# Input normalisation shared by two engines, gate transposes moved ahead of the products, four expert row buffers, and the combine sum on the tensor engine

**Profile.** How to read it: one execution, slowest core, us unless ns; L and a number is a source line. 1 busy time by engine, 2 the same in 40 slices (tenths; PEclk the granted TensorE clock), 3 DMA queues, 4 the chain that set the end, 5 groups by cost and what they waited for, 6 DMA issues and landing times. The chain is left out here.

```text
span 2283.8 us, 40233 instructions
## 1 busy us (share of the span) xinstructions
PE 1966.1 (86%) x12414; PEld 1620.9 (71%) x12414; DVE 1147.7 (50%) x2701; ACT 1078.2 (47%) x1868; POOL 478.8 (21%) x411
## 2 busy tenths in 40 slices
PE   1579999999999999689999999995525999999950
PEld 1467777777777777578888888884415988889840
DVE  6666767767777676442222222223556333333348
ACT  0357777777777777542222222223613333333334
POOL 5660000000000000000000000001330666666644
PEclk9989999999999999899999999997957999999985
DMA  3333111111111111332222222213775888888868
GB/s 97 81 99 119 66 51 65 63 60 57 63 65 51 63 65 52 114 112 82 83 82 83 82 83 82 84 63 113 214 223 151 210 202 205 206 206 208 202 172 259
DMA packets 162470, 264.90 MB, mean 116 GB/s; under 512 B 21342, under 2 KB 113884, under 8 KB 162228
## 3 DMA queue, kind: packets, MB, share of 16 engines
q1 hardware_dynamic: 136988, 220.03, 28.7%
q0 software_dynamic: 25056, 40.61, 10.8%
q10 hardware_dynamic: 312, 2.92, 0.4%
HBM read 175.71 MB, written 94.22 MB: 118 GB/s over the span
## 5 line engine op out<-in xcount | busy, mean ns | idle before, releaser
L683 PE MATMUL sum_ps_b<-h,counts 128*128 128x512 f32 x2401 | 653.1, 408 | 0.0
L1166 PE MATMUL sum_ps_p<-h,wide 128*128 128x512 f32 x2401 | 559.5, 393 | 8.5 <-DVE wide L1100 8.5
L1166 PEld LDWEIGHTS sum_ps_p<-h,wide 128*128 128x128 f32 x2401 | 449.1, 189 | 100.8 <-DVE wide L1100 8.9
L683 PEld LDWEIGHTS sum_ps_b<-h,counts 128*128 128x128 f32 x2401 | 423.0, 189 | 71.7
L706 ACT ACTIVATE counts<-group_ps 128x784 fp32r<-128x784 f32 x392 | 323.5, 825 | 201.5 <-PE group_ps L674 201.4
L1248 POOL MEMSET gate_w_sb<- 128x256 f32 x1 | 0.3, 306 | 1405.1 <-POOLq L332 1405.1
L636 DVE TENSOR_TENSOR lo_onehot<-iota,loT 128x1024 bf16<-128x1024 f16 x392 | 267.8, 683 | 0.0
L674 PEld LDWEIGHTS group_ps<-key_onehot,lo_onehot 128*128 128x128 bf16 x3136 | 176.8, 116 | 101.1 <-issue 84.4
L674 PE MATMUL group_ps<-key_onehot,lo_onehot 128*128 128x98 bf16 x3136 | 227.3, 215 | 5.7 <-DVE lo_onehot L636 5.7
L630 DVE TENSOR_TENSOR key_onehot<-key_table,keyT 128x784 bf16<-128x784 f16 x392 | 218.2, 557 | 2.1 <-PE group_ps L674 1.1
L1726 PE MATMUL ye_ps<-ew,hidT 128*128 x912 | 215.6, 379 | 0.0
(11 more groups left out here) (244 smaller groups left out, 2151.7 us busy)
## 6 DMA issues: line engine op xcount, KB each, us to landing
expert_w<-in_L_ffn_w SPq DMA_DIRECT2D x114, 512.0 KB, 4.5
counts<-count_bytes SPq DMA_DIRECT2D x49, 784.0 KB, 3.3
bytes_in<-counts SPq DMA_DIRECT2D x49, 784.0 KB, 4.3
y_parts<-moe_sums SPq DMA_DIRECT2D x48, 256.0 KB, 3.3
ew<-in_L_ffn_w SPq DMA_DIRECT2D x4, 2048.0 KB, 17.8
moe_sums<-zero_row POOLq DMA_DIRECT2D x1, 6784.0 KB, 22.6
z_t<-zt_b SPq DMA_DIRECT2D x49, 128.0 KB, 1.7
zt_in<-z_t SPq DMA_DIRECT2D x49, 128.0 KB, 2.2
```

Of the source, the lines that this page charges most:

```text
L683: last = pe.matmul(s.sum_ps[1 - r][:], counts[1 - r][:, h, :], m.h[:, h, :, :].rearrange("p a d -> p (a d)"), start=(h == 0), stop=(h == N ...
L1166: last = pe.matmul(s.sum_ps[r][:], counts[r][:, h, :], m.h[:, h, :, :].rearrange("p a d -> p (a d)"), start=(h == 0), stop=(h == NT - 1))
```

**Starting point.**

| What | Value |
|---|---|
| Profiled execution: its own time, and its span | 2285.55 us, 2283.8 us |
| Busy share of the span: TensorE, VectorE, ScalarE, GpSimd | 86%, 50%, 47%, 21% |
| Input stage, about 84 to 160 us: one pair | 2.60 us |
| Input stage: GpSimd normalisation, 49 tiles (L430) | 59.3 us, 1218 ns each |
| Gate stage, about 1575 to 1675 us: one pair | 3.65 us |
| Expert stage, about 1759 to 2206 us: an undisturbed tile | 3.72 us |
| Combine stage, about 2208 to 2284 us: one pair | 2.59 us |
| Combine: the sums on VectorE, 24 full pairs (L1845) | 21.9 us, 914 ns each |
| Whole run: mean rate of the DMA queues | 116 GB/s |

**Computes.**

```python
def gcn_conv(z, W, b, row, col, n):                 # n = 6250 nodes, 206,250 edges with the loops
    deg = segment_sum(ones, col, n)
    dis = where(deg > 0, rsqrt(deg), 0.0)
    h = z @ W                                       # 256 -> 256
    return segment_sum(h[row] * (dis[row] * dis[col])[:, None], col, n) + b

def gnn(x, edges, ...):
    z = batchnorm(relu(gcn_conv(x, W0, b0, ...)), g0, bt0)
    return batchnorm(relu(gcn_conv(z, W1, b1, ...)), g1, bt1)

def ffn(x, ...):                                    # 16 experts, 256 -> 512 -> 256, top 2
    vals, idx = top_k(x @ gate_w + gate_b, 2)
    w = softmax(vals)
    expert_out = relu(x @ w1 + b1) @ w2 + b2        # only the two chosen experts are used
    y = x + sum_k(w[k] * expert_out[idx[k]])
    return layernorm(y) * gamma + beta

x = x + gnn(layernorm(x), edges, ...)
out = x + ffn(layernorm(x), ...)
```

**Change tried.** Input stage: GpSimd normalises the first tile of a pair only, and ScalarE the second, with a shift that VectorE computes; the reciprocal and what follows it run two pairs behind the statistics, and the row ring has six buffers. Gate stage: TensorE's transposes of a pair stand ahead of the products of the pair before it. Expert stage: four row buffers, three gathers ahead. Combine stage: TensorE sums the two accumulators by two products with the identity into PSUM, and VectorE and ScalarE read the sum there.

```diff
 def input_stage(nc, m, x, w0):
-    RING, LHS = 4, 3
+    RING, LHS, MV = 6, 3, 4
...
                     pool.wait_ge(s_rstd, b + 1)
-                    for t in range(tiles_of(b)):
-                        last = pool.tensor_scalar(xs[b % RING][:, t, :], xs[b % RING][:, t, :], mv[b % 3][:, t, 0:1], rstd[b % 3][:, t:t + 1],
-                                                  ALU.subtract, ALU.mult)
-                    last.then_inc(s_xn, 1)
+                    pool.tensor_scalar(xs[b % RING][:, 0, :], xs[b % RING][:, 0, :], mv[b % MV][:, 0, 0:1], rstd[b % 3][:, 0:1],
+                                       ALU.subtract, ALU.mult).then_inc(s_xn, 1)
...
-                    if 1 <= b <= NB:
-                        a = b - 1
+                    if 2 <= b < NB + 2:
+                        a = b - 2
                         dve.wait_ge(s_root, a + 1)
...
+                        dve.scalar_tensor_tensor(out=shift[a % 3][:], in0=mv[a % MV][:, 1, 0:1], scalar=-1.0, in1=rstd[a % 3][:, 1:2],
+                                                 op0=ALU.mult, op1=ALU.mult).then_inc(s_shift, 1)
...
+                        act.wait_ge(s_shift, a + 1)
+                        act.activation(xs[a % RING][:, 1, :], xs[a % RING][:, 1, :], ACT.Identity, bias=shift[a % 3][:],
+                                       scale=rstd[a % 3][:, 1:2]).then_inc(s_xna, 1)
...
 def gate_stage (TensorE's loop)
                     if b + 2 < NB:
                         back(b + 2)
-                    if b >= 2:
-                        (products of pair b - 2)
                     if 1 <= b <= NB:
                         (transposes of pair b - 1)
+                    if b >= 2:
+                        (products of pair b - 2)
...
 def expert_stage(nc, m, ew1, eb2):
-    XE, YE, WE = 2, 3, 3
+    XE, YE, WE = 4, 3, 3
...
-                gather(0)
+                for t in range(XE - 1):
+                    gather(t)
                 for t in range(MT + 3):
-                    if t + 1 < MT:
-                        gather(t + 1)
+                    if t + XE - 1 < MT:
+                        gather(t + XE - 1)
...
 def combine_stage(nc, m, gamma, out):
-        total = sb("y_sum", [P, 2, D], 3)
+        total = [ctx.enter_context(nc.psum_tensor(f"y_sum{i}", [P, 2, D], F32)) for i in range(3)]
...
-                        dve.wait_ge(s_in[b % RING], 32 * (b // RING + 1))
-                        wait(dve, s_norm, b - 2)
-                        dve.tensor_tensor(total[b % 3][:, 0:n, :], y[b % RING][:, 0, 0:n, :], y[b % RING][:, 1, 0:n, :], ALU.add).then_inc(s_y, 1)
...
+            @block.tensor
+            def _(pe):
+                for b in range(NB):
+                    n = tiles_of(b)
+                    pe.wait_ge(s_in[b % RING], 32 * (b // RING + 1))
+                    wait(pe, s_norm, b - 2)
+                    for k in range(2):
+                        last = pe.matmul(total[b % 3][:, 0:n, :].rearrange("p t d -> p (t d)"), m.ident[:],
+                                         y[b % RING][:, k, 0:n, :].rearrange("p t d -> p (t d)"), start=(k == 0), stop=(k == 1))
+                    last.then_inc(s_y, 1)
```

More of the change, by code:

```diff
@@ L383, in row_tiles, with second @@
     return store[2 * b * P:(2 * b + n) * P, :].rearrange("(t p) d -> p t d", p=P)
+def second(b):
+    return min(b, NT // 2)
 def input_stage(nc, m, x, w0):
-    RING, LHS = 4, 3
+    RING, LHS, MV = 6, 3, 4
     with ExitStack() as ctx:
@@ L397, in input_stage @@
         w = ctx.enter_context(nc.sbuf_tensor("w0_sb", [P, 2, D], F32))
-        st, mv, root, rstd = sb("ln0_stats", [P, 2, 6], 2), sb("ln0_mv", [P, 2, 2], 3), sb("ln0_root", [P, 2], 2), sb("ln0_rstd", [P, 2], 3)
+        st, mv, root, rstd = sb("ln0_stats", [P, 2, 6], 2), sb("ln0_mv", [P, 2, 2], MV), sb("ln0_root", [P, 2], 3), sb("ln0_rstd", [P, 2], 3)
+        shift = sb("ln0_shift", [P, 1], 3)
         pt = [ctx.enter_context(nc.psum_tensor(f"xt_ps{i}", [P, 512], F32)) for i in range(2)]
@@ L401, in input_stage @@
         s_x = [sem(f"x_in{i}") for i in range(RING)]
-        s_w, s_st, s_mv, s_root, s_rstd, s_xn, s_tr, s_zero, s_lhs, s_h = (sem(n) for n in (
-            "w0_in", "ln0_stats_ready", "ln0_mv_ready", "ln0_root_ready", "ln0_rstd_ready", "xn_ready", "xt_ready", "x_tail_zeroed",
-            "lhs0_ready", "h0_ready"))
+        s_w, s_st, s_mv, s_root, s_rstd, s_shift, s_xn, s_xna, s_tr, s_zero, s_lhs, s_h = (sem(n) for n in (
+            "w0_in", "ln0_stats_ready", "ln0_mv_ready", "ln0_root_ready", "ln0_rstd_ready", "ln0_shift_ready", "xn_ready", "xn_by_scalar",
+            "xt_ready", "x_tail_zeroed", "lhs0_ready", "h0_ready"))
         s.hi, s.split = sem("h0_hi_ready"), sem("h0_split")
@@ L428, in _ @@
                     pool.wait_ge(s_rstd, b + 1)
-                    for t in range(tiles_of(b)):
-                        last = pool.tensor_scalar(xs[b % RING][:, t, :], xs[b % RING][:, t, :], mv[b % 3][:, t, 0:1], rstd[b % 3][:, t:t + 1],
-                                                  ALU.subtract, ALU.mult)
-                    last.then_inc(s_xn, 1)
+                    pool.tensor_scalar(xs[b % RING][:, 0, :], xs[b % RING][:, 0, :], mv[b % MV][:, 0, 0:1], rstd[b % 3][:, 0:1],
+                                       ALU.subtract, ALU.mult).then_inc(s_xn, 1)
             @block.vector
             def _(dve):
-                for r in range(3):
+                for r in range(MV):
                     dve.memset(mv[r][:], 1.0)
-                for b in range(NB + 5):
+                for b in range(NB + 6):
                     if b == NB - 1:
@@ L441, in _ @@
                         dve.memset(xs[b % RING][96:P, 0, :], 0.0).then_inc(s_zero, 1)
-                    if 1 <= b <= NB:
-                        a = b - 1
+                    if 2 <= b < NB + 2:
+                        a = b - 2
                         dve.wait_ge(s_root, a + 1)
                         wait(dve, s_xn, a - 2)
-                        dve.reciprocal(rstd[a % 3][:], root[a % 2][:]).then_inc(s_rstd, 1)
+                        wait(dve, s_xna, second(a - 2))
+                        dve.reciprocal(rstd[a % 3][:], root[a % 3][:]).then_inc(s_rstd, 1)
                     if b < NB:
@@ L452, in _ @@
                         last.then_inc(s_st, 1)
-                    if b >= 5:
-                        a = b - 5
+                    if 2 <= b < NB + 2 and tiles_of(b - 2) == 2:
+                        a = b - 2
+                        dve.wait_ge(s_rstd, a + 1)
+                        dve.scalar_tensor_tensor(out=shift[a % 3][:], in0=mv[a % MV][:, 1, 0:1], scalar=-1.0, in1=rstd[a % 3][:, 1:2],
+                                                 op0=ALU.mult, op1=ALU.mult).then_inc(s_shift, 1)
+                    if b >= 6:
+                        a = b - 6
                         dve.wait_ge(s.hi, min(2 * a + 2, NT))
@@ L459, in _ @@
                         dve.wait_ge(s_st, b + 1)
-                        wait(dve, s_root, b - 2)
-                        wait(dve, s_xn, b - 2)
+                        wait(dve, s_root, b - MV + 1)
+                        wait(dve, s_xn, b - MV + 1)
+                        wait(dve, s_shift, second(b - MV + 1))
                         for t in range(tiles_of(b)):
-                            last = dve.bn_aggr(mv[b % 3][:, t, :], st[b % 2][:, t, :])
+                            last = dve.bn_aggr(mv[b % MV][:, t, :], st[b % 2][:, t, :])
                         last.then_inc(s_mv, 1)
@@ L468, in _ @@
                 pe.wait_ge(s_w, 16)
[L469 to L474, removed]
+                for b in range(NB + 1):
+                    if b < NB:
+                        pe.wait_ge(s_xn, b + 1)
+                        pe.wait_ge(s_xna, second(b + 1))
+                        wait(pe, s_lhs, b - 1)
+                        for t in range(tiles_of(b)):
                             for c in range(2):
-                                last = pe.transpose(pt[a % 2][:, t * D + c * P:t * D + (c + 1) * P], xs[a % RING][:, t, c * P:(c + 1) * P], m.ident[:])
+                                last = pe.transpose(pt[b % 2][:, t * D + c * P:t * D + (c + 1) * P], xs[b % RING][:, t, c * P:(c + 1) * P], m.ident[:])
                         last.then_inc(s_tr, 1)
-                    if b >= 3:
-                        a = b - 3
+                    if b >= 1:
+                        a = b - 1
                         pe.wait_ge(s_lhs, a + 1)
@@ L488, in _ @@
             def _(act):
[L489 to L494, removed]
-                        a = b - 2
+                for b in range(NB + 5):
+                    if 2 <= b < NB + 2 and tiles_of(b - 2) == 2:
+                        a = b - 2
+                        act.wait_ge(s_shift, a + 1)
+                        act.activation(xs[a % RING][:, 1, :], xs[a % RING][:, 1, :], ACT.Identity, bias=shift[a % 3][:],
+                                       scale=rstd[a % 3][:, 1:2]).then_inc(s_xna, 1)
+                    if 3 <= b < NB + 3:
```

(33 more changed lines are left out.)

**Estimate beforehand.** Each stage had its own limit: the gate's ring, TensorE in experts and input, transfer queues in combine. Savings of 15 + 10 + 4 + 1 = 30 us gave 2260 us, range 2244 to 2276.

**Outcome.** The edit saved 1.7% of the run time.

The changed kernel took 2250.44 us (median of four executions, 2247.79 to 2254.88) against 2289.08 us for the kernel before on the same chip, a ratio of 0.9833 with a 95% interval of 0.9816 to 0.985. The profiled execution took 2250.01 us, its span is 2248.3 us.

| Stretch, from and to | before us | after us | difference |
|---|---|---|---|
| Input: first statistics to last product | 74.0 | 64.4 | -9.6 |
| Last product of the first graph sum to the first work of the projection | 16.4 | 13.7 | -2.7 |
| Gate: first normalisation to last logits | 102.5 | 87.6 | -14.9 |
| Experts: first copy of transposed rows to last finished tile | 440.8 | 428.9 | -11.9 |
| Combine: last expert tile to the end | 83.1 | 87.0 | +3.9 |

A forecast was written before the change was run, and what follows sets the result against it.

The forecast's parts named there:

- The gate, forecast 15 us: Gate stage: transposes placed ahead of the products shorten a pair from 3.65 to about 2.75 us; 15 us counted.
- the products' 0.89 us leave the ring: Gate stage: the next copy's transposes no longer wait behind the gate products; at most 20 us over 23 steady pairs.
- 5 us off for the transfers: Gate stage: 786 kB a pair needs 286 GB/s, full queues near 300 GB/s; 15 us counted of at most 20.
- The experts, forecast 10 us: Expert stage: three gathers ahead remove most of the 15 us of row waits beyond the first tile's; 10 us counted.
- the waits for gathered rows are single late transfers: Expert stage: of 27.9 us of row waits, buffers cannot remove the first tile's 12.7 but should remove most others.
- The input, forecast 4 us: Input stage: GpSimd's 59.3 us lose half, a pair falls from 2.60 to about 2.4 us, less a longer fill; 4 us.
- TensorE is itself busy 61.6 of the 76 us: Input stage: TensorE's own busy time lets a pair fall only from 2.60 to about 2.4 us.
- The combine, forecast 1 us of gain: Combine stage: VectorE loses 22 of 62.9 busy us, but queues and TensorE's half-clock start leave 1 us of gain.
- the ring from statistics through ScalarE's normalisation: Combine stage: this chain of dependent steps allows about 2.2 us a pair instead of 2.59.
- full queues take over before it: Combine stage: transfer queues already at share 0.82, about 304 GB/s in the steady part, become the limit almost at once.
- The strongest way to a slower kernel: Combine stage: TensorE stays at 0.50 clock, about 3.4 us a pair, adding 20 us, for 2309 us; slower given 0.04.

**Why the prediction was right in its total and wrong in two of its parts.**

The main cause of the 38.6 us is three stages whose pair or tile was set by one removable wait or one slow step. With the gate's new order alone the kernel became 18.4 us faster, with the four row buffers alone 11.4 us. No run has the input stage's change alone; the whole change with the old combine stage put back stands 41.7 us below the kernel before, which leaves 11.9 us for it, and the traces show 9.6 us in that stage and 2.7 us in a stretch behind the first graph sum. The combine stage gave some 3.5 us back. The forecast, 2260 us in a range of 2244 to 2276, held the measured 2250.4, by a sum of 30 us made of 15 (gate), 10 (experts), 4 (input) and 1 (combine). That the total came so near is in part luck: the input stage gave 5.6 us more than its term and the stretch behind the graph sum 2.7 us that no term had, while the combine stage came out nearly 5 us worse.

**The gate, forecast 15 us: right.** The step was that the products' 0.89 us leave the ring of copy, normalisation, transposes back, transposes and copy. Pairs went from 3.65 to 2.83 to 2.89 us, so 0.76 to 0.82 us of the 0.89 came through; ScalarE's wait before its copy fell from 34.8 to 14.3 us in the stage. The stage lost 14.9 us in the whole change and 17.8 with the order alone. Some 4 of the 14.9 us come from two pairs at the start, where the granted clock was still 0.50 (1.2 GHz): they took 5.34 and 4.95 us before, and 3.63 and 2.83 after, the second of these mostly at full clock. The forecast took 5 us off for the transfers, and they did take a part back: the longest pairs after the change, 3.38, 3.57 and 3.95 us, are those in which ScalarE waits 0.45, 0.63 and 1.02 us for its input from memory. No run tried that wait.

**The experts, forecast 10 us: right, a little small.** The step was that the waits for gathered rows are single late transfers that more buffers hide, all but the first. With two buffers they came 26 times in the whole stage, 30.2 us; with four, and nothing else changed, only the first tile's 12.8 us stays, and the stage lost 11 to 12 us. A shortage of rate would have moved the waits to the expert weights, and there one of 1.9 us is all that came.

**The input, forecast 4 us, measured 9.6: the size was off.** The failed term is that TensorE is itself busy 61.6 of the 76 us, so that a pair falls only from 2.60 to about 2.4 us. That read the length of overlapping matmul bars as time that TensorE needs. After the change its work stands without a gap, and the starts show the true need:

```profile
117.18 0.57 PEld L487 LDWEIGHTS xt_ps<-ident,x_rows 128*128 128x128 f32 x4
...
117.39 0.60 PE L487 MATMUL xt_ps<-ident,x_rows 128*128 128x128 f32 x4
117.72 1.60 PEld L495 LDWEIGHTS h_ps<-w_sb,lhs 128*128 128x128 f32 x8
117.83 1.89 PE L495 MATMUL h_ps<-w_sb,lhs 128*128 128x256 f32 x8
...
119.56 0.60 PE L487 MATMUL xt_ps<-ident,x_rows 128*128 128x128 f32 x4
```

Bars of 0.60 and 1.89 us add up to 2.49, yet the next pair starts after 2.17 us: four transposes take 0.44 us from start to start and the products 1.73. (The trace records each f32 product as two matmuls: eight records for the four products of a pair.) The trace of the kernel before held this need, too. Its third to sixth pairs, before GpSimd sets the pace, start 2.16 to 2.17 us apart:

```profile
96.89 0.60 PE L476 MATMUL xt_ps<-ident,x_rows 128*128 128x128 f32 x4
97.32 1.89 PE L484 MATMUL h_ps<-w_sb,lhs 128*128 128x256 f32 x8
99.05 0.60 PE L476 MATMUL xt_ps<-ident,x_rows 128*128 128x128 f32 x4
```

From the third pair's transposes to those of the twenty-second the stage took 47.8 us before and 41.2 after. That is 6.7 of the 9.6 us; the rest lies at the start and the end of the stage. The Trainium skill says this in "Perfetto Trace Analysis", section "Identifying the Most-Contended Engine": matmul busy time is no good measure of how near TensorE is to its limit, and the share of weight loads is one to use instead. The traces agree: before, weight loads took 48.4 of the 76 us (64%), where the matmul bars said 81%; and in the steady pair after the change the bars of the weight loads, 0.57 and 1.60 us, fill its 2.17 us. Both parts of this change count. With GpSimd doing both tiles again a pair took 2.42 us and the kernel 5.6 us more; so the lag of two pairs and the deeper ring hide the handoff (0.18 us in which GpSimd waited for VectorE's reciprocal between two pairs), and the split removes the rest.

**The combine, forecast 1 us of gain, measured a loss: the mechanism was wrong.** The failed step is that the ring from statistics through ScalarE's normalisation allows about 2.2 us a pair, and that full queues take over before it. The ring left out one member: VectorE scales a pair by gamma before it does anything else for the next ones, and the pair it scales is the one that ScalarE is normalising at that moment. In the timeline after the change (start, length, engine, line, idle before):

```profile
2180.60 0.14 DVE L1875 SCALAR_TENSOR_TENSOR ln_shift<-ln_mv,ln_rstd 128x2 f32<-128x2 f32 x1
...
2180.78 0.99 ACT L1904 ACTIVATE y_norm<-y_sum,ln_shift,ln_rstd 128x256 f32<-128x256 f32 x2 [1.37 <-DVE ln_shift L1875]
...
2181.80 0.69 DVE L1861 TENSOR_TENSOR y_scaled<-y_norm,gamma_sb 128x512 f32<-128x512 f32 x1 [0.83 <-ACT y_norm L1904]
...
2182.41 0.16 DVE L1866 RECIPROCAL ln_rstd<-ln_root 128x2 f32<-128x2 f32 x1
...
2182.48 0.74 DVE L1871 BATCH_NORM_STATS2 ln_stats<-y_sum 128x6 f32<-128x256 f32 x2
...
2183.14 0.15 DVE L1875 SCALAR_TENSOR_TENSOR ln_shift<-ln_mv,ln_rstd 128x2 f32<-128x2 f32 x1
```

Shift, normalisation, scaling, statistics, shift: 2.54 us, against 2.59 before. Before the change VectorE's 0.97 us addition stood exactly in the gap where ScalarE normalises:

```profile
2242.05 1.06 ACT L1882 ACTIVATE y_norm<-y_sum,ln_shift,ln_rstd 128x256 f32<-128x256 f32 x2 [1.35 <-DVE ln_shift L1864]
2242.16 0.97 DVE L1845 TENSOR_TENSOR y_sum<-y_parts 128x512 f32<-128x512 f32 x1
...
2243.14 0.69 DVE L1850 TENSOR_TENSOR y_scaled<-y_norm,gamma_sb 128x512 f32<-128x512 f32 x1
```

Taken off, it left 0.83 us of waiting in its place. The proof is the run with the scaling moved to the end of VectorE's loop (and six buffers): 2.14 us a pair and 10 us off the kernel, against the same six buffers without the move. In its timeline the scaling no longer waits, and the reciprocal waits 0.43 us for ScalarE's root instead:

```profile
2195.97 0.99 ACT L1904 ACTIVATE y_norm<-y_sum,ln_shift,ln_rstd 128x256 f32<-128x256 f32 x2 [0.97 <-DVE ln_shift L1869]
...
2196.08 0.67 DVE L1882 TENSOR_TENSOR y_scaled<-y_norm,gamma_sb 128x512 f32<-128x512 f32 x1
...
2197.18 0.17 DVE L1860 RECIPROCAL ln_rstd<-ln_root 128x2 f32<-128x2 f32 x1 [0.43 <-ACT ln_root L1910]
```

So the second half of the step, full queues, falls too: 303 GB/s at a share of 0.97 was demand, not a limit, and 363 GB/s went through over 20 us in that run. The same section of the Trainium skill's "Perfetto Trace Analysis" advises against judging the queues by occupancy, and here the measurement agrees.

The loss itself has two parts in the trace. The first result comes 1.5 us later after the last expert tile (18.8 for 17.3 us), and first to last result takes 63.1 us for 60.7, through some pairs of 3 to 3.8 us. The first part is not shown to be the sum's: with the old combine stage put back alone the first result comes after 18.6 us as well. In the long pairs TensorE waits for its loads, up to 2.33 us; with six buffers instead of four the long pairs vanish (59.3 us). That a load comes late because it stands in one queue behind the store of an earlier result is read from the program's order and was not tried by itself, as the run deepened the buffers of both.

**The strongest way to a slower kernel**, TensorE at half clock through the combine with two products of 3.4 us a pair, did not come: the granted clock was 0.91 over the stage and 1.00 in the 20 us after the first result. The price was near: the two products of the first pair, four records, ran while the clock was 0.50 (1.2 GHz) and took 3.69 us. But that was one pair; at full clock they took 1.95 us:

```profile
2171.24 3.69 PE L1892 MATMUL y_sum<-y_parts,ident 128*128 128x512 f32 x4 [10.02 <-DMA y_parts<-moe_sums]
...
2181.92 1.95 PE L1892 MATMUL y_sum<-y_parts,ident 128*128 128x512 f32 x4 [0.59 <-ACT y_norm L1904]
```

**What to carry to other kernels.**

When work is taken off a full engine, ask what stood behind it in that engine's order: if the next instruction needs another engine's latest result, the freed time becomes a wait, and moving that instruction one place later can be worth more than the work removed. Find the ring that sets a loop by following start to start through all engines, the order inside each one included, and take TensorE's need from start-to-start distances, not from bar lengths. A share of the transfer queues near 1 was no limit here: ask whether the waits stay with more buffers and a shorter ring.

**What was not expected of the hardware.**

Between the last product of the first graph sum and the projection's first work, code that the change does not touch, there are 16.0 to 16.4 us in the three kernels with the old input stage and 13.6 to 13.8 us in the five with the new one. VectorE's wait there after its last statistics is 6.78 us before and 4.15 after. That is 2.7 us of the gain. The traces put it at one place: all engines branch past a block that is skipped, and VectorE takes 2.8 to 3.1 us from the end of its branch to its next instruction in the three kernels and 0.5 us in the five, the other engines at most 0.43 us in all eight. Why VectorE is late there was not tried.

The queues carried 363 GB/s over 20 us while the profile's share read 1.06, where 303 GB/s had read 0.97: the share does not grow in proportion to the rate.
